# A transformer block in one program on one core: in the first round, q of the second group is projected along with k; the output projection goes by tile pairs; half of one beta moves to DVE; a weight split moves behind two exps

## The chip, the cores and the metric

The kernel runs on one core of a Trainium2 chip. The metric is device time in microseconds of one execution. Three runs of the kernel before took 497.28, 497.71 and 498.92 us (median 497.71).

The core has a matrix engine (PE; its weight loads are listed apart as PEld), a vector engine (DVE), a scalar engine (ACT), a further elementwise engine (POOL), and a queue that issues transfers (SP). Each works through its own instruction list in order, and they wait for each other by semaphores. PE writes to eight accumulation banks ("banks"); DVE and ACT read and write these, POOL does not.

## The reference

64 sequences of 64 tokens with 256 features pass one conditioned transformer layer and one conditioned layer norm. Every row of the condition `t` (64 numbers for each sequence) makes the gammas, betas and alphas.

```python
def _ada_rmsnorm(x, t, gamma_w, beta_w):
    return gamma * x * rsqrt(mean(x * x) + 1e-6) + beta      # gamma = t @ gamma_w.T, beta = t @ beta_w.T

def _attention(x, W_q, W_k, W_v, W_o):                        # 16 heads of 16
    q, k, v = split(x @ W_q.T), split(x @ W_k.T), split(x @ W_v.T)
    attn = softmax(scale * q @ k.T)
    return (attn @ v) @ W_o.T

x = x + a_alpha * _attention(_ada_rmsnorm(x, t, attn_gamma_w, attn_beta_w), W_q, W_k, W_v, W_o)
x = x + f_alpha * (silu(h @ gate_w.T) * (h @ hidden_w.T) @ out_w.T + out_b)   # h = _ada_rmsnorm(x, t, ffn...)
out = ((layernorm(x) * weight + bias) + tanh(t @ lin_w.T + lin_b)) * weight + bias
```

## The kernel before

The 4096 tokens are worked in eight groups (g = 0 to 7) of 512 tokens, which is four token tiles of 128. To get float32 accuracy, an operand is split in a high half and a low half: ACT rounds a copy (the high half), and DVE or POOL subtracts it from the original (the low half). A product is then made of three passes, high by high, low weight by high operand, high weight by low operand, over two halves of the 256 features, six matmuls in all (`passes`). The last two of the six need the low half of the operand.

The program is written by hand, one list for each engine, and each list has the same rounds: `first` (attention of group 0), `head(1)`, `main(1)`, `head(2)`, then a loop over `main(i)` and `head(i + 1)`, and `last(7)`. `main(g)` does the scores, softmax and output projection of group g between the eight feed-forward chunks of group g - 1; `head(g)` does k, v and q of group g and, between them, the transposes and the split of `x2` (the residual after attention) of group g - 1. While `first` runs, ACT and POOL also split the weights as they arrive (`cut_hi(n)`, `cut_lo(n)`).

The places that the change touches:

- `first` on ACT: `cut_hi(3)` stands before `exp(0, 0)` and `exp(0, 1)`, the first two of the four softmax exponentials of group 0. POOL's `cut_lo(3)` waits for `cut_hi(3)`.
- `o_proj(g)` on PE (L630): the output projection, 24 matmuls for the token tiles 0 to 3. Tiles 0 and 1 lie in bank 6, tiles 2 and 3 in bank 7. It waits for the high half of the attention output (`o_hi`), and, before the low passes, for its low half (`o_lo`). When tiles 0 and 1 are done it raises `op_mm`, and again after tiles 2 and 3; for each, DVE's `residual1` (L1230, L1232) does the two operations of a pair of tiles. DVE's `stats_x2` (L1112), `norm2` and the scaling to `x2n` (L1249) follow.
- `head(1)` on PE: k (`project_qk`, L470, 12 matmuls in banks 4 and 5), three of four tiles of v (L505), four filler matmuls (`warm_up`, L428), the eight transposes of `x2n` (L651), then q (L470) in the same banks 4 and 5, after ACT has evicted k (`k_ready`). k waits for the low half of `xs` (`xs_lo`, POOL L1442) at its fifth matmul.
- After the transposes, for each of two halves of the features: DVE multiplies by gamma (L1255), POOL adds beta (L1451), ACT makes the high half of `x2s` (L945), POOL the low half (L1456). `gate_hidden(0, 0)` on PE (L680) needs the high halves for its first eight matmuls and the low halves for its last four.
- DVE's four evictions of q (`q_out`, L1171) and ACT's four (`pair_q`, L883) take turns between the two banks of q. The scores of group 1 need both. The last tile of v is projected by `v_rest`, after the scores have begun.

```python
def head(g, ln=True):
    k_proj(g)
    v_proj(g)
    if not ln:
        warm_up(wqk[:, 0, 0], WARM_NORM, 0)
    transpose_x2(g - 1)
    if ln:
        ffn_out(g - 2, CH - 1)
    q_proj(g)
```

## Time and profile before

| | |
|---|---|
| profiled execution | 497.6 us, span 495.8 us |
| median of three runs | 497.71 us |
| PE matmul busy | 474.9 us (96%) |
| PE weight loads busy | 399.2 us (81%) |
| DVE busy | 376.2 us (76%) |
| POOL busy | 270.9 us (55%) |
| ACT busy | 241.3 us (49%) |

The span goes from the first to the last instruction that the profiler saw; the execution's own time is 1.8 us longer. Busy time of an engine is a mean over the first round, the six full rounds between, and the last one, which do not have the same limits. The ends of PE's matmuls are modelled, so where one engine waits for another the weight loads (PEld) tell more exactly when PE went on.

### The profile page before, as it was taken

What the parts mean: (1) busy time and instruction counts of PE and PEld (TensorE: products, weight loads), DVE (VectorE), ACT (ScalarE), POOL (GpSimd) and SP (SyncE); (2) the same over time, 40 slices, a digit from 0 to 9 for tenths busy, and PEclk for the clock granted to TensorE, in tenths of its full rate; (3) what the DMA queues carried; (4) which work ended last, traced back from release to release, by engine and by line L of the source; (5) the groups of instructions that cost most, each with busy time, mean ns of one, the idle gap of its engine ahead of it and who ended that gap; (6) DMA issues with size and microseconds to landing.
All of it is one profiled execution on the core that took longest, in us unless ns stands there. A gap on an engine that the chain in (4) does not pass through costs nothing.

```text
span 495.8 us, 11725 instructions
## 1 busy us (share of the span) xinstructions
PE 474.9 (96%) x4465; PEld 399.2 (81%) x4465; DVE 376.2 (76%) x778; ACT 241.3 (49%) x355; POOL 270.9 (55%) x179
## 2 busy tenths in 40 slices
PE   7888999999999999999999999999999999999990
PEld 4666778898879888898888988888888978888890
DVE  5879676578876889778876888777895798594636
ACT  3873754256452655437462654437562466323330
POOL 3267555644477543955468544764548445526471
PEclk9999999999999999999999999999999999999996
DMA  8573086302723054500942036410834014500131
GB/s 197 154 201 108 1 216 141 55 2 49 209 73 78 1 156 98 147 1 0 250 64 88 0 102 152 115 34 0 198 87 117 0 44 129 128 1 14 30 73 56
DMA packets 36058, 44.21 MB, mean 89 GB/s; under 512 B 3136, under 2 KB 31040, under 8 KB 36032
## 3 DMA queue, kind: packets, MB, share of 16 engines
q1 hardware_dynamic: 36032, 43.85, 34.7%
q8 instruction: 18, 0.29, 0.3%
q14 instruction: 8, 0.07, 0.0%
HBM read 35.18 MB, written 4.47 MB: 80 GB/s over the span
## 4 chain that ended last, share of the span: by engine, by line
PE 86%; DVE 6%; POOL 3%; ACT 3%; DMA 1%; issue 1%; DVEq 0%; SPq 0%; POOLq 0%
PE banks L680 33%; PE banks L699 18%; PE banks L470 9%; PE banks L576 6%; PE banks L505 4%; PE banks L630 4%; PE banks L594 3%; PE banks L599 3%; PE banks L581 1%; PE banks L539 1%; PE banks L428 1%; PE banks L651 1%; POOL hs L1490 1%; DMA work_c<-xn 1%; POOL wout L1495 0%
## 5 line engine op out<-in xcount | busy, mean ns | idle before, releaser
L680 PE MATMUL banks<-x2s,gh 128*128 128x512 f32 x768 | 190.5, 397 | 0.0
L680 PEld LDWEIGHTS banks<-x2s,gh 128*128 128x128 f32 x768 | 140.5, 188 | 30.3 <-ACT x2s L945 0.4
L1490 POOL TENSOR_TENSOR hs<-act_t,hs 128x512 fp32r<-128x512 f32 x64 | 82.2, 1286 | 147.2 <-ACT hs L924 114.1
L699 PE MATMUL banks<-wout,hs 128*128 128x256 f32 x768 | 104.6, 286 | 0.8 <-POOL hs L1490 0.8
L699 PEld LDWEIGHTS banks<-wout,hs 128*128 128x128 f32 x768 | 97.7, 188 | 6.2 <-POOL hs L1490 1.2
L924 ACT ACTIVATE hs<-act_t 128x512 fp32r<-128x512 f32 x64 | 40.3, 630 | 87.2 <-DVE act_t L1266 81.2
L1262 DVE SCALAR_TENSOR_TENSOR act_t<-act_t,banks 128x512 f32<-128x512 f32 x64 | 43.9, 686 | 43.8 <-ACT act_t L917 43.2
L917 ACT ACTIVATE act_t<-banks 128x512 f32<-128x512 f32 x64 | 38.1, 596 | 74.4 <-PE banks L680 71.2
L470 PE MATMUL banks<-xs,wqk 128*128 128x512 f32 x192 | 47.4, 395 | 2.5 <-POOL xs L1442 1.6
L1194 DVE RECIPROCAL work_c<-banks 128x512 f32<-128x512 f32 x14 | 47.0, 3355 | 3.0 <-PE banks L594 3.0
L1266 DVE SCALAR_TENSOR_TENSOR act_t<-act_t,banks 128x512 f32<-128x512 f32 x64 | 44.0, 687 | 5.7 <-PE banks L680 2.4
L470 PEld LDWEIGHTS banks<-xs,wqk 128*128 128x128 f32 x192 | 34.8, 188 | 10.6 <-POOL xs L1442 2.0
L1177 DVE TENSOR_REDUCE smax<-banks 128x16 bf16<-128x1024 f32 x32 | 37.5, 1217 | 4.4 <-PE banks L539 4.4
L576 PE MATMUL banks<-qpair,kpar 64*128 64x128 f32 x512 | 36.5, 282 | 0.4 <-DVE negmax L1183 0.4
L934 ACT ACTIVATE pt<-banks 128x1024 f32<-128x1024 f32 x32 | 31.9, 1020 | 8.0 <-PE banks L581 6.8
L576 PEld LDWEIGHTS banks<-qpair,kpar 64*128 64x128 f32 x512 | 31.2, 187 | 4.0 <-issue 3.1
L867 ACT ACTIVATE kpair<-banks,cst 128x1024 bf16<-128x1024 f32 x16 | 16.9, 1110 | 22.2 <-PE banks L470 22.2
L1446 POOL TENSOR_TENSOR os<-work_c,os 128x512 fp32r<-128x512 f32 x16 | 20.6, 1289 | 12.0 <-ACT os L940 12.0
L505 PE MATMUL banks<-wv,xs 128*128 128x256 f32 x192 | 26.1, 286 | 0.0
L505 PEld LDWEIGHTS banks<-wv,xs 128*128 128x128 f32 x192 | 24.4, 191 | 1.4
L1171 DVE TENSOR_SCALAR qpar<-banks,cst 128x512 bf16<-128x512 f32 x32 | 21.8, 744 | 4.7 <-PE banks L470 4.7
L1230 DVE TENSOR_TENSOR banks<-banks,row_aa 128x512 f32<-128x512 f32 x16 | 11.1, 695 | 18.7 <-PE banks L630 18.7
(125 smaller groups left out, 664.9 us busy)
## 6 DMA issues: line engine op xcount, KB each, us to landing
xtok<-x_in SPq DMA_DIRECT2D x8, 512.0 KB, 5.0
work_c<-xn SPq DMA_DIRECT2D x16, 256.0 KB, 3.6
xres<-x_in SPq DMA_DIRECT2D x8, 512.0 KB, 6.6
row_aa<-rows_dram SPq DMA_DIRECT2D x16, 256.0 KB, 6.6
row_af<-rows_dram SPq DMA_DIRECT2D x16, 256.0 KB, 7.2
row_b<-rows_dram SPq DMA_DIRECT2D x16, 256.0 KB, 5.9
shift<-rows_dram SPq DMA_DIRECT2D x16, 256.0 KB, 6.0
y<-final SPq DMA_DIRECT2D x7, 512.0 KB, 3.2
```

Of the source, the lines that this page charges most:

```text
L470: last = mm(banks[:, base + m, :], wqk[:, a, k, c:c + P], xs[:, b, k, :], start=(n == 0), stop=(n == 5))
L505: last = mm(banks[:, base + t // 2, D * (t % 2):D * (t % 2) + D], xs[:, a, k, P * t:P * t + P], wv[:, b, k, :], start=(n == 0), stop=(n == 5))
L576: mm(region(i, half), kpar[r, h, b], qpair[r, h, :, L * b:L * b + L], start=(i == 0), stop=False)
L680: last = mm(banks[:, base + part, :], gh[:, a, k, w:w + P], x2s[:, b, k, :], start=(n == 0), stop=(n == 5))
L699: last = mm(banks[:, t // 2, D * (t % 2):D * (t % 2) + D], hs[:, c % 2, b, P * t:P * t + P], wout[:, a, c, :], start=(c == 0 and a == b an ...
L917: nc.scalar.activation(act_t[:, c % 2, :], banks[:, base, :], ACT.Tanh, scale=0.5)\
L924: nc.scalar.activation(hs[:, c % 2, 0, :], act_t[:, c % 2, :], ACT.Copy).then_inc(h_hi, 1)
L1177: V.tensor_reduce(smax[:, :, 8 * n:8 * n + 8], banks[:, base:base + 2, :].rearrange("p a (x c) -> p a x c", c=L), AX.X, ALU.max).then_inc( ...
L1194: V.reciprocal(work_c[:, 0, :], banks[:, den_bank, :]).then_inc(o_steps, 1)
L1262: V.scalar_tensor_tensor(out=a, in0=a, scalar=1.0, in1=banks[:, base, :], op0=ALU.add, op1=ALU.mult).then_inc(h_steps, 1)
L1266: V.scalar_tensor_tensor(out=a, in0=a, scalar=0.5, in1=banks[:, base + 1, :], op0=ALU.mult, op1=ALU.mult).then_inc(h_steps, 1)
L1490: tt(hs[:, c % 2, 1, :], act_t[:, c % 2, :], hs[:, c % 2, 0, :].bitcast(F32), ALU.subtract)\
```

## The change

Five edits.

- ACT: `cut_hi(3)` stands behind `exp(0, 0)` and `exp(0, 1)`.
- PE, every group: `o_proj` does the high passes of tiles 0 and 1, then their low passes, then tiles 2 and 3. For group 0 the high passes of tile 2 also stand before the wait for the low half. One start flag now serves both tiles of a bank.
- PE, `head(1)` only: a new function `second_kq` projects k into banks 4 and 5 and q into banks 0 and 1, first the 16 high matmuls of both, then the eight low ones. v and the transposes follow, then five fillers in bank 5, once ACT has evicted k. `v_rest(1)` waits for DVE's evictions of q, since it writes to bank 0.
- DVE and POOL, group 0 only: the beta of the second feature half of x2 is added by DVE, right after its two gammas, and not by POOL.
- The readers of q of group 1 take it from bank 0.

```diff
-WARM_LOADS, WARM_LAST_MAX, WARM_MAX, WARM_OUTPUT, WARM_NORM = 3, 2, 5, 10, 4
+WARM_LOADS, WARM_LAST_MAX, WARM_MAX, WARM_OUTPUT, WARM_NORM = 3, 2, 5, 10, 5
...
+        def bank_of_q(g):
+            return 4 if rowed(g) else 0
...
                 if rowed(g):
                     pe.wait_ge(x3_steps, X3 * (g - 1))
+                else:
+                    pe.wait_ge(q_ready, 4 * g + 4)
                 project_v(-(V_EARLY // 2), range(V_EARLY, TT))
...
-                                  wo[:, a, k, :], start=(n == 0), stop=(n == 5))
+                                  wo[:, a, k, :], start=(n == 0 and t % 2 == 0), stop=(n == 5 and t % 2 == 1))
...
                 tile(0, range(4))
-                tile(2, range(4))
+                tile(1, range(4))
+                if not later(g):
+                    tile(2, range(4))
                 pe.wait_ge(o_lo, 2 * g + 2)
                 tile(0, range(4, 6))
-                tile(1, range(6)).then_inc(op_mm, 1)
-                tile(2, range(4, 6))
+                tile(1, range(4, 6)).then_inc(op_mm, 1)
+                tile(2, range(4 if not later(g) else 0, 6))
                 tile(3, range(6)).then_inc(op_mm, 1)
...
+            def second_kq():
+                pe.wait_ge(xs_hi, 2)
+                for low in range(2):
+                    for which, base, done in ((1, 4, k_mm), (0, bank_of_q(1), q_mm)):
+                        for m in range(G):
+                            c = D * which + P * m
+                            for n in ((4, 5) if low else range(4)):
+                                k, a, b = passes[n]
+                                if b and which:
+                                    pe.wait_ge(xs_lo, 2)
+                                last = mm(banks[:, base + m, :], wqk[:, a, k, c:c + P], xs[:, b, k, :],
+                                          start=(n == 0), stop=(n == 5))
+                        if low:
+                            last.then_inc(done, 1)
...
-                k_proj(g)
+            def head(g):
+                if rowed(g):
+                    k_proj(g)
+                else:
+                    second_kq()
                 v_proj(g)
-                if not ln:
-                    warm_up(wqk[:, 0, 0], WARM_NORM, 0)
                 transpose_x2(g - 1)
-                if ln:
+                if rowed(g):
                     ffn_out(g - 2, CH - 1)
-                q_proj(g)
+                    q_proj(g)
+                else:
+                    pe.wait_ge(k_ready, 4 * g + 4)
+                    warm_up(wqk[:, 0, 0], WARM_NORM, 5)
...
                 for k in range(KD):
-                    act.wait_ge(x2_beta, KD * g + k + 1)
+                    if later(g):
+                        act.wait_ge(x2_beta, KD * g + k)
+                    else:
+                        act.wait_ge((x2_beta, first_beta)[k], 1)
...
-                cut_hi(3)
                 exp(0, 0)
                 exp(0, 1)
+                cut_hi(3)
                 cut_hi(4)
...
+            def beta_first():
+                dve.wait_ge(x2_gamma, KD)
+                V.tensor_tensor(by_token(x2g[:, 1, :]), by_token(x2g[:, 1, :]), table(BF, 0, 1), ALU.add)\
+                    .then_inc(first_beta, 1)
...
                 gamma_x2(0)
+                beta_first()
                 q_out(1)
...
             def beta_x2(g):
-                for k in range(KD):
+                for k in range(KD if later(g) else 1):
```

The order on PE, from the output projection of group 0 (`wo,os`) over k (and, after the change, q) of group 1 (`xs,wqk`) and v (`wv,xs`) to the fillers and the first transposes of `x2n`. Before:

```order
L630 MATMUL banks<-wo,os 128x256 [waits o_hi,stage_lo,stage_hi]
L630 MATMUL banks<-wo,os 128x256 x7
L630 MATMUL banks<-wo,os 128x256 [waits o_lo]
L630 MATMUL banks<-wo,os 128x256 x15
L470 MATMUL banks<-xs,wqk 128x512 [waits xs_hi]
L470 MATMUL banks<-xs,wqk 128x512 x3
L470 MATMUL banks<-xs,wqk 128x512 [waits xs_lo] x2
L470 MATMUL banks<-xs,wqk 128x512 x6
L505 MATMUL banks<-wv,xs 128x256 [waits p_ready]
L505 MATMUL banks<-wv,xs 128x256 x17
L428 MATMUL banks<-wqk 128x512 x4
L651 MATMUL banks<-cst,x2n 128x128 [waits x2n_scaled]
```

The same place on PE after the change:

```order
L637 MATMUL banks<-wo,os 128x256 [waits o_hi,stage_lo,stage_hi]
L637 MATMUL banks<-wo,os 128x256 x11
L637 MATMUL banks<-wo,os 128x256 [waits o_lo]
L637 MATMUL banks<-wo,os 128x256 x11
L724 MATMUL banks<-xs,wqk 128x512 [waits xs_hi]
L724 MATMUL banks<-xs,wqk 128x512 x15
L724 MATMUL banks<-xs,wqk 128x512 [waits xs_lo] x4
L724 MATMUL banks<-xs,wqk 128x512 x4
L510 MATMUL banks<-wv,xs 128x256 [waits p_ready]
L510 MATMUL banks<-wv,xs 128x256 x17
L660 MATMUL banks<-cst,x2n 128x128 [waits x2n_scaled]
```

Twelve projections instead of eight stand before the wait for the low half of `os`, sixteen matmuls of k and q instead of four before the wait for the low half of `xs`, and the transposes follow v with no fillers between.

On ACT, from the last placement of v of group 0 (`vblk`) to its first split of the attention output (`os`). Before:

```order
L902 ACTIVATE vblk<-work_c 64x4x8x16 x2
L842 ACTIVATE gh<-x 128x1024
L934 ACTIVATE pt<-banks 128x2x4x128 x2
L842 ACTIVATE gh<-act_t 128x1024
L934 ACTIVATE pt<-banks 128x2x4x128 x2
L940 ACTIVATE os<-work_c 128x512
```

The same place on ACT after the change:

```order
L931 ACTIVATE vblk<-work_c 64x4x8x16 x2
L963 ACTIVATE pt<-banks 128x2x4x128 x2
L871 ACTIVATE gh<-x 128x1024
L871 ACTIVATE gh<-act_t 128x1024
L963 ACTIVATE pt<-banks 128x2x4x128 x2
L969 ACTIVATE os<-work_c 128x512
```

The split of a quarter of the gate weights (`gh<-x`) has changed places with the first two exps (`pt`).

## Rows read from the trace of the kernel before

**Rows 1.** The page's chain that ended last, share of the span by engine.

```profile
PE 86%; DVE 6%; POOL 3%; ACT 3%; DMA 1%; issue 1%; DVEq 0%; SPq 0%; POOLq 0%
```

**Rows 2.** Windows: stretch, length, busy time of each engine, clock, DMA share, GB/s.

```profile
115.00:172.00 57.00, 57.00 (x549) 48.54 (x548) 45.58 (x91) 28.81 (x44) 32.65 (x22) 1.00 0.34 89
```

**Rows 3.** Timeline, 28 to 45 us: start, length, engine, line, operation, count [idle before].

```profile
28.97 0.42 PE L581 MATMUL banks<-negmax,sel 64*128 64x128 bf16 x8
28.98 1.06 ACT L842 ACTIVATE gh<-x 128x1024 fp32r<-128x1024 f32 x1
...
29.94 1.92 ACT L934 ACTIVATE pt<-banks 128x1024 f32<-128x1024 f32 x2
...
30.14 0.42 PE L581 MATMUL banks<-negmax,sel 64*128 64x128 bf16 x8
...
41.37 1.29 POOL L1446 TENSOR_TENSOR os<-work_c,os 128x512 fp32r<-128x512 f32 x1 [0.30 <-ACT os L940]
41.40 1.01 PEld L630 LDWEIGHTS banks<-wo,os 128*128 128x128 f32 x8 [0.54 <-issue]
...
42.71 1.96 PEld L630 LDWEIGHTS banks<-wo,os 128*128 128x128 f32 x16 [0.30 <-POOL os L1446]
43.32 1.06 ACT L857 ACTIVATE xs<-xn 128x1024 fp32r<-128x1024 f32 x1
44.07 0.70 DVE L1230 TENSOR_TENSOR banks<-banks,row_aa 128x512 f32<-128x512 f32 x1 [0.78 <-PE banks L630]
```

**Rows 4.** Timeline, 47 to 57 us.

```profile
47.39 1.68 PEld L470 LDWEIGHTS banks<-xs,wqk 128*128 128x128 f32 x8 [2.01 <-POOL xs L1442]
...
49.11 2.33 PEld L505 LDWEIGHTS banks<-wv,xs 128*128 128x128 f32 x18
...
51.37 0.78 PEld L428 LDWEIGHTS banks<-wqk 128*128 128x128 f32 x4
...
52.19 1.02 PEld L651 LDWEIGHTS banks<-cst,x2n 128*128 128x128 f32 x8
...
53.38 1.29 DVE L1255 TENSOR_TENSOR x2g<-banks,tabs 128x512 f32<-128x512 f32 x2 [1.35 <-PE banks L651]
...
53.71 2.59 PEld L470 LDWEIGHTS banks<-xs,wqk 128*128 128x128 f32 x12 [0.50 <-ACT kpar L872]
...
54.15 2.04 POOL L1451 TENSOR_TENSOR x2g<-x2g,tabs 128x512 f32<-128x512 f32 x2 [6.81 <-DVE x2g L1255]
55.23 0.63 ACT L945 ACTIVATE x2s<-x2g 128x512 fp32r<-128x512 f32 x1 [0.86 <-POOL x2g L1451]
56.15 2.54 POOL L1456 TENSOR_TENSOR x2s<-x2g,x2s 128x512 fp32r<-128x512 f32 x2
...
56.91 2.40 PEld L680 LDWEIGHTS banks<-x2s,gh 128*128 128x128 f32 x11 [0.38 <-ACT x2s L945]
```

**Rows 5.** Timeline, 44 to 52 us, DVE and POOL alone.

```profile
44.98 2.36 POOL L1442 TENSOR_TENSOR xs<-xn,xs 128x1024 fp32r<-128x1024 f32 x1
...
46.74 0.87 DVE L1112 CUSTOM_DVE_ANT_0 x2n<-x 128x256 f32<-128x256 f32 x1
...
50.89 1.14 DVE L1249 TENSOR_SCALAR x2n<-x,nt 128x256 f32<-128x256 f32 x4
```

**Rows 6.** Timeline, 431 to 448 us, the last round.

```profile
431.26 2.95 PEld L630 LDWEIGHTS banks<-wo,os 128*128 128x128 f32 x24
...
433.60 0.70 DVE L1230 TENSOR_TENSOR banks<-banks,row_aa 128x512 f32<-128x512 f32 x1 [2.70 <-PE banks L630]
...
434.94 0.69 DVE L1230 TENSOR_TENSOR banks<-banks,row_aa 128x512 f32<-128x512 f32 x1
...
443.15 1.30 POOL L1490 TENSOR_TENSOR hs<-act_t,hs 128x512 fp32r<-128x512 f32 x1 [10.22 <-ACT hs L924]
...
447.76 0.54 PEld L699 LDWEIGHTS banks<-wout,hs 128*128 128x128 f32 x4 [0.51 <-POOL hs L1490]
```

**Rows 7.** Windows of PE's weight loads: stretch, length, busy, granted clock, DMA, GB/s.

```profile
45.00:48.40 3.40, 1.19 (x7) 1.00 0.00 0
```

More of the change, by code:

```diff
@@ L184, in build @@
         x2_gamma, x2_beta, x2s_hi, x2s_lo = map(sem, ("x2_gamma", "x2_beta", "x2s_hi", "x2s_lo"))
+        first_beta = sem("first_beta")
         tanh_ready, h_steps, h_hi, h_lo = map(sem, ("tanh_ready", "h_steps", "h_hi", "h_lo"))
@@ L702, in ffn_out @@
                 last.then_inc(out_mm, 1)
-            def head(g, ln=True):
-                k_proj(g)
+            def second_kq():
[17 more added lines that the diff above has]
+                    second_kq()
                 v_proj(g)
-                if not ln:
-                    warm_up(wqk[:, 0, 0], WARM_NORM, 0)
                 transpose_x2(g - 1)
-                if ln:
+                if rowed(g):
                     ffn_out(g - 2, CH - 1)
-                q_proj(g)
+                    q_proj(g)
+                else:
+                    pe.wait_ge(k_ready, 4 * g + 4)
+                    warm_up(wqk[:, 0, 0], WARM_NORM, 5)
             def first():
@@ L829, in _ @@
             first()
-            head(1, ln=False)
+            head(1)
             main(1)
@@ L875, in pair_q @@
             def pair_q(g):
-                base = 4 if later(g) else 0
+                base = bank_of_q(g)
                 act.wait_ge(q_mm, g + 1)
@@ L1163, in q_out @@
             def q_out(g):
-                base = 4 if later(g) else 0
+                base = bank_of_q(g)
                 dve.wait_ge(q_mm, g + 1)
```

## The prediction

> **What bounds the kernel now.** I read the chain of waits first [rows 1]: 86% of the chain that ended last is TensorE (PE), with 6% DVE, 3% POOL and 3% ACT. The windows then say where those other engines come in. From 115 to 172 us, one round of the steady loop, PE is busy 57.00 of 57.00 us at a granted clock of 1.00 [rows 2]; an edit that only makes DVE, ACT or POOL earlier there is worth nothing. So I went to the two ends of the program, where PE waits, with the timeline: the first round (28 to 60 us) and the last one (431 to 448 us). In the first round PE's weight loads stand idle 0.30 us for the low half of `os` in the output projection [rows 3], 2.01 us for the low half of `xs` in the k projection [rows 4], then run 4 filler matmuls, and stand 0.38 us for `x2s` before the first gate matmuls [rows 4]. In the last round they stand 0.51 us for a low half of `hs` [rows 6]. Only these can give time back.
>
> The profiled execution took 497.6 us, of which 495.8 is the span; the three runs have a median of 497.71. I sum against 497.6 and add the 0.1 at the end.
>
> **The change part by part.**
>
> *The weight split behind the two exps.* The split ran from 28.98 to 30.04, while the first block of scores was done at 30.14 - 0.75 = 29.39 (its negmax matmuls, 28.97 + 0.42) [rows 3]. The first exp started at 29.94, so it can start 0.5 earlier. The second needs the second block, done at 30.14 + 0.42 = 30.56, where the pair of exps (1.92 for two) was at 30.90 [rows 3]: 0.3 earlier, less a start delay, 0.25. The sums, reciprocals and `os` behind it wait for the second exp, so 0.25 is what the chain gets. What is late next: the split now ends near 32.65, and POOL's low half of it starts some 0.4 later. POOL stood idle 0.30 us for ACT right before its second `os` split at 41.37 [rows 3], and that split itself moves 0.25 forward with ACT; the idle covers most of the 0.4, so POOL's low half of `os` still comes about 0.2 earlier. Value 0.25, ends 0 (POOL takes it back) and 0.5.
>
> *Output projection, first group.* Before, 8 high matmuls at 41.40, a wait of 0.30, then 16 from 42.71 in 1.96 (0.1225 each) to 44.67 [rows 3]. Now 12 high ones stand ahead of the wait: from 41.15 they end at 41.15 + 12 x 0.1225 = 42.62, when the low half is there (it came at 41.37 + 1.29 = 42.66 and now comes some 0.2 earlier). So 24 matmuls end at 44.1, 0.55 earlier. The 16th, which releases DVE's first residual, is at 43.1 against 43.7, so DVE starts at 43.5 and not at 44.07 [rows 3]. But DVE does not keep this: its first sum of squares of x2 took 0.87 at 46.74 and ended, at 47.61, only when POOL's split (44.98 + 2.36 = 47.34) was through [rows 5]. POOL moves by about 0.2, so DVE's normalised x2, done at 50.89 + 1.14 = 52.03 [rows 5], comes 0.2 earlier, at about 51.8 (a low end of 0).
>
> *q along with k.* Before, PE did 4 k matmuls, waited, did 8 in 1.68 from 47.39, 18 v loads from 49.11 to 51.37, 4 fillers, then the transposes at 52.19, done at 53.21; q (12 in 2.59) came after them at 53.71 [rows 4]. Now 24 k and q matmuls stand first, 16 of them needing no low half. The high half of `xs` is there at 43.32 + 1.06 - 0.25 = 44.13 [rows 3], so they start at 44.2; the 16 end at 44.2 + 16 x 0.216 = 47.65, after the low half (47.34 less 0.2): the 2.01 us wait is filled. 24 x 0.216 = 5.2, 18 v 2.26, transposes 1.02: done at 52.7, against 53.21. The swap costs 2.6 of q and saves 1.6 to 2.0 of wait and 0.8 of fillers, about even; the gain of 0.5 is the earlier start. Ends: PE starts k no earlier than before (44.67), which leaves 0.1; and DVE's own end (51.8, plus the last two transposes 0.26, 52.1), 1.1. I take 0.5. k itself is done after 20 of the 24, at 48.5 and not 49.07, so its evictions on ACT are earlier too and stay hidden.
>
> *x2, its beta and the gate.* Everything from DVE's gamma at 53.38 moves by this 0.5. On top: POOL did two betas in 2.04 from 54.15, and its first `x2s` low half waited for the second, starting at 56.15 though its own high half was done at 55.23 + 0.63 = 55.86 [rows 4]. With one beta gone to DVE, POOL starts it at 55.92, a gain of 0.23, and the low halves (2.54) end 0.23 earlier; the gate's second low matmul waits for those. The high split of the second half followed POOL's second beta (54.15 + 2.04 = 56.19) and now follows the first split on ACT (55.86), a gain of 0.33, so the low half's 0.23 is what comes last. The added DVE instruction is 128x512, both inputs in SBUF; the nearest rows are POOL's at 1.02 and DVE's gamma at 0.645 each [rows 4]; I take 0.69. Queued behind it are the four q evictions of DVE; their input is ready after the 24 matmuls (49.4), so they start at about 55.3 and not after q's old end (53.71 + 2.59 = 56.3). They take turns with ACT's q evictions and end, I estimate, near 58.6, when the gate's 12 matmuls end (56.91 + 2.40 = 59.31 less 0.73): cover just enough. Then the added wait of PE's last v tile costs nothing.
>
> DVE's 0.87 us beside POOL's split [rows 5] shows that an operation of this kind can stand until POOL's is through. The Trainium skill says so as a rule ("SBUF — State Buffer", Who interferes with whom): a DVE tensor_tensor with both inputs in SBUF and a GpSimd operation that reads SBUF exclude each other. The trace agrees with it: the square sum ended 0.27 after POOL. By this, DVE's beta starts only when POOL's first beta is through (54.15 + 1.02 - 0.5 = 54.67) and ends at 55.3, 0.5 later than alone; ACT is busy with the first half until 55.36, so the sum stays as it is, at most 0.1 less.
>
> First round: 0.5 + 0.23 = 0.73, ends 0.3 and 1.3. The fillers move into the wait behind the transposes, where nothing is due.
>
> *Rounds 2 to 7.* The projection order gives nothing where PE is full [rows 2].
>
> *Last round.* PE's 24 start at 431.26 with no wait (2.95) [rows 6]. DVE's first residual waits for the 16th matmul, 433.60; now for the 12th, 0.49 earlier, 433.11. Its second pair needs the 24th in both: 434.21 plus the same lag of 0.38 = 434.59, against 434.94. So DVE's chain through the norm, the feed of chunk 5 and POOL's `hs` at 443.15 comes 0.35 earlier. POOL's queue (hs, two betas, hs) is what the 0.51 us wait of PE at 447.76 is for [rows 6]: it shrinks to 0.16. Value 0.35, ends 0 (the transposes behind a gate chunk of PE hold it) and 0.51 (the whole wait).
>
> Sum: 0.73 + 0.35 = 1.08. 497.6 - 1.1 = 496.5, and to the median 496.6.
>
> **The rivals.**
>
> *Even swap:* the k-q-v line on PE is the bound, the 0.25 of the exp is eaten by POOL's later low half, and the last round is held by PE's own transposes. For it: 24 + 18 + 8 matmuls stand in one line now. Against: POOL's idle before both `os` splits. Gain 0.3 + 0 to 0.1: 497.3.
>
> *All of it:* every term at its upper end, 1.3 + 0.51 = 1.8: 495.9. From a gain of 1.5 on it is told from no change. For it: the x2 transposes could start as soon as DVE's 51.8. Against: PE's line in front of them.
>
> *Slower, by the clock:* now PE stands from the transposes' end (52.7) to `x2s` (55.5) with only 5 fillers of 0.2 (1.0 busy of 2.8). If the granted clock fell to the lower of its two levels (1.2 for 2.4 GHz), each of the next 512-column matmuls would take 0.22 more; five of them eat the whole gain, and the 12 of the first gate chunk with 12 of the next cost 24 x 0.22 = 5.3: 497.7 + 4.2 = 501.9. Against it: from 45.00 to 48.40 PE loaded weights for 1.19 of 3.40 us and the clock stayed at 1.00 [rows 7].
>
> *It does not do what it says:* the added wait for q on the last v tile could put the q evictions on PE's path; they end at 58.6 where the gate ends, so at worst 0.3 of the first round goes, 496.9, inside the forecast.
>
> **How the numbers follow.** Forecast (gain 0.4 to 1.45) 0.60, even swap 0.14, all of it 0.20, slower 0.06. About 0.3% (1.5 us) is what a measurement of this kernel can tell from no change. So faster: 0.20 and 0.02 for a median that lies low, 0.22; within: 0.60 + 0.14 - 0.02 = 0.72; slower 0.06. The range goes from the upper ends of all terms, 495.9, to no gain with a median 0.3 high, 498.0 (the three runs before spread from 497.28 to 498.92, so a median of three can lie that far off).
>
> **What would show it.** The exps start near 29.45 and 30.6; no wait for `os` in the projection; one dense line of 24 k and q, 18 v and 8 transposes from 44.2 to 52.7; DVE's beta about 1 us long because of POOL; the first gate chunk's end 0.7 earlier; the loop 57.0 a round as before; and PE's wait at 447 shrunk to about 0.16. It is wrong if the k-q line waits for the low half of `xs`, if the granted clock falls after 53 us, or if PE's first gate matmuls wait for q.

## The result and the profile after

The kernel after takes 496.21 us (median of ten runs, 496.06 to 497.89), the kernel before 498.26 us in the ten runs beside it (497.16 to 498.92). The ratio over the runs compared is 0.9968 [0.9955, 0.9980], 0.32% faster (the medians alone would give 0.41%). In most kernels here the executions fall in two groups some 1.5 us apart, and half of the ten of before, but only two of the ten of after, lie in the upper one, so ratio and medians overstate the change: inside the lower group the medians are 497.35 and 496.21, 1.1 us or 0.23% apart, and I account with the profiled executions, which for these two kernels are both of that group.

The profiled execution of after took 496.21 us with a span of 494.4, against 497.6 and 495.8: 1.4 us less, or 0.28%. The chain that ended last, share of the span by engine, now reads, against [rows 1]:

```profile
PE 89%; DVE 5%; POOL 3%; ACT 1%; DMA 1%; issue 1%; DVEq 0%
```

Three points more of it are PE and two fewer ACT: less of the chain leads through the elementwise engines, and more of it is PE's own work. Where, the timeline of PE's weight loads in the first round tells (kernel after; start, length, engine, line, operation, count, idle before):

```profile
28.71 0.35 PEld L588 LDWEIGHTS banks<-negmax,sel 64*128 64x128 bf16 x8
...
41.02 2.91 PEld L637 LDWEIGHTS banks<-wo,os 128*128 128x128 f32 x24 [0.54 <-issue]
...
44.04 5.31 PEld L724 LDWEIGHTS banks<-xs,wqk 128*128 128x128 f32 x24
...
49.39 2.33 PEld L510 LDWEIGHTS banks<-wv,xs 128*128 128x128 f32 x18
...
51.67 0.90 PEld L660 LDWEIGHTS banks<-cst,x2n 128*128 128x128 f32 x8
...
53.09 0.99 PEld L433 LDWEIGHTS banks<-wqk 128*128 128x128 f32 x5 [0.52 <-ACT kpar L901]
...
55.32 0.19 PEld L689 LDWEIGHTS banks<-x2s,gh 128*128 128x128 f32 x1 [1.24 <-issue]
...
55.81 1.69 PEld L689 LDWEIGHTS banks<-x2s,gh 128*128 128x128 f32 x8 [0.30 <-ACT x2s L977]
...
57.87 0.53 PEld L689 LDWEIGHTS banks<-x2s,gh 128*128 128x128 f32 x3 [0.37 <-POOL x2s L1494]
...
60.01 2.63 PEld L689 LDWEIGHTS banks<-x2s,gh 128*128 128x128 f32 x12
```

The wait of 0.30 us inside the output projection [rows 3] and the one of 2.01 us inside k [rows 4] are gone: 24 projections, 24 of k and q, 18 of v and 8 transposes stand in one line from 41.02 to 51.67 + 0.90 = 52.57, against 53.21. What took the place of the waits stands behind the line: five fillers, then 1.24 us without a load until ACT's first high half of `x2s` is there, then the gate, which waits twice more, for ACT's second high half and for POOL's low half. Its first chunk ends at 57.87 + 0.53 = 58.40, against 56.91 + 2.40 = 59.31 [rows 4].

The last round (kernel after, same columns):

```profile
430.30 2.95 PEld L637 LDWEIGHTS banks<-wo,os 128*128 128x128 f32 x24
...
432.15 0.70 DVE L1262 TENSOR_TENSOR banks<-banks,row_aa 128x512 f32<-128x512 f32 x1 [2.22 <-PE banks L637]
...
433.50 0.70 DVE L1262 TENSOR_TENSOR banks<-banks,row_aa 128x512 f32<-128x512 f32 x1
...
443.71 3.15 PEld L708 LDWEIGHTS banks<-wout,hs 128*128 128x128 f32 x24
```

DVE's first residual comes 1.85 us after PE's first projection, where it took 2.34 [rows 6], and the 24 loads that PE broke with a wait of 0.51 us for POOL's `hs` at 447.76 [rows 6] now follow each other for 3.15 us.

Four distances between rows of PE's weight loads split the whole span, and the same four are read from every kernel below. A is from the first `negmax,sel` load after 28 us to the first load of the output projection of group 0, B from there to the second gate chunk of group 0 (the rows at 41.02 and 60.01 above), C from there to the first load of the last output projection (430.30), D from there to the end of the span.

| kernel | median us | ratio to before | profiled span | A | B | C | D |
|---|---|---|---|---|---|---|---|
| before | 498.26 | | 495.8 | 12.54 | 19.52 | 370.34 | 64.5 |
| after | 496.21 | 0.9968 [0.9955, 0.9980] | 494.4 | 12.31 | 18.99 | 370.29 | 64.1 |
| before, new projection order only | 497.31 | 0.9995 [0.9985, 1.0005] | 496.4 * | 12.50 | 19.52 | 370.34 | 64.1 |
| after, old projection order | 497.00 | 0.9987 [0.9973, 1.0000] | 495.1 | 12.30 | 19.18 | 370.29 | 64.5 |
| after, q not along with k | 497.68 | 0.9996 [0.9981, 1.0010] | 495.1 | 12.31 | 19.33 | 370.53 | 64.0 |
| after, beta on POOL | 496.76 | 0.9983 [0.9969, 0.9998] | 494.8 | 12.31 | 19.27 | 370.38 | 64.0 |
| after, split before the exps | 496.55 | 0.9983 [0.9971, 0.9995] | 494.7 | 12.50 | 19.03 | 370.39 | 64.0 |
| after, beta read from a bank | 496.43 | 0.9968 [0.9954, 0.9982] | 495.8 * | 12.30 | 19.01 | 370.29 | 64.0 |
| after, a weight split in POOL's idle time | 497.81 | 1.0009 [0.9997, 1.0021] | 496.1 | 12.30 | 20.56 | 370.28 | 64.0 |
| after, no fillers | 497.63 | 0.9991 [0.9978, 1.0004] | 495.7 | 12.30 | 20.36 | 370.16 | 64.0 |
| after, another split earlier | 495.89 | 0.9962 [0.9949, 0.9974] | 493.8 | 12.31 | 19.01 | 369.61 | 64.1 |
| after, more fillers at the start | 496.25 | 0.9958 [0.9944, 0.9973] | 494.4 | 12.31 | 19.01 | 370.36 | 64.0 |
| all that paid, and more | 495.18 | 0.9936 [0.9922, 0.9951] | 493.3 | 12.30 | 18.65 | 369.57 | 64.0 |

The spans with * are of executions in which PE's clock fell before 20 us (last section), ahead of A; their A to D stand beside the others. Ratios go against the runs of before on the same chip; medians of different rows can come from different chips. Spans have one decimal, so D is good to 0.1. For the split before the exps the median and ratio are those of ten runs, and the span and distances are from a second profile of the same kernel.

Before to after: A 0.23, B 0.53, C 0.05, D 0.44, together 1.25. The other 0.15 of the 1.4 lies ahead of A, where the change has no instruction on PE: the row at 28.71 stood at 28.86. I count it to the loading of the first data, which is not shown, since this front moves from kernel to kernel (28.71 to 28.95 in the executions without *).

### The profile page after: what moved, and what is told of

The parts are those of the page before. It is cut to its first block, busy times and chain, and to the rows that moved or that the text cites. A ratio compares the mean times of both kernels' runs of the same rounds, so it can differ in the third digit from the quotient of the medians.

```text
span 494.4 us, 11722 instructions
## 1 busy us (share of the span) xinstructions
PE 474.1 (96%) x4466; PEld 399.3 (81%) x4466; DVE 377.0 (76%) x779; ACT 241.9 (49%) x355; POOL 270.0 (55%) x178
## 4 chain that ended last, share of the span: by engine, by line
PE 89%; DVE 5%; POOL 3%; ACT 1%; DMA 1%; issue 1%; DVEq 0%
PE banks L689 36%; PE banks L708 19%; PE banks L475 8%; PE banks L583 6%; PE banks L510 5%; PE banks L637 5%; PE banks L601 3%; PE banks L606 3%; POOL gh L1533 1%; PE banks L546 1%; DVE smax L1209 1%; PE banks L660 1%; PE banks L588 1%; PE banks L724 1%; DMA xtok<-x_in 1%
## 5 line engine op out<-in xcount | busy, mean ns | idle before, releaser
L475 PE MATMUL banks<-xs,wqk 128*128 128x512 f32 x168 | 41.2, 394 | 0.7 <-ACT xs L882 0.7
L475 PEld LDWEIGHTS banks<-xs,wqk 128*128 128x128 f32 x168 | 30.5, 188 | 7.3 <-ACT xs L882 1.0
L637 PE MATMUL banks<-wo,os 128*128 128x256 f32 x192 | 24.3, 282 | 0.1
```

Of the source, the lines that this page charges most:

```text
L475: last = mm(banks[:, base + m, :], wqk[:, a, k, c:c + P], xs[:, b, k, :], start=(n == 0), stop=(n == 5))
L637: last = mm(banks[:, 6 + t // 2, D * (t % 2):D * (t % 2) + D], os_[:, b, k, P * t:P * t + P], wo[:, a, k, :], start=(n == 0 and t % 2 == 0 ...
```

## The experiments

### The new order of the output projection alone, and everything but it

Theory: the order is worth nothing in the first round as long as PE then waits for POOL's `xs`, and all of the last round's gain. The first of the two is before with this edit alone; the second is after with the edit taken back.

```diff
-                                  wo[:, a, k, :], start=(n == 0), stop=(n == 5))
+                                  wo[:, a, k, :], start=(n == 0 and t % 2 == 0), stop=(n == 5 and t % 2 == 1))
...
                 tile(0, range(4))
-                tile(2, range(4))
+                tile(1, range(4))
+                if not later(g):
+                    tile(2, range(4))
                 pe.wait_ge(o_lo, 2 * g + 2)
                 tile(0, range(4, 6))
-                tile(1, range(6)).then_inc(op_mm, 1)
-                tile(2, range(4, 6))
+                tile(1, range(4, 6)).then_inc(op_mm, 1)
+                tile(2, range(4 if not later(g) else 0, 6))
```

> The kernel before with only the new order of the output projection. Theory (the steps of the prediction): nothing in the first round, because k still waits for the low half of xs, which POOL ends at 47.34, and DVE's sum of squares still waits for POOL; second gate chunk's weight loads as before, 60.9 (give or take the start of the run, 0.15). Nothing in the loop. 0.35 to 0.5 in the last round, PE's wait of 0.51 for hs gone. Span 495.3. Rival (the order also buys the 0.3 of the wait for os in the first round): 60.6 and a span of 495.0. Rival (all of the gain comes from it): 494.4.

> The changed kernel with the old order of the output projection. Theory: in the first round PE waits some 0.3 for the low half of os again, and the dense line of k, q, v and transposes starts and ends 0.3 later; in the last round the 0.47 are lost: 0.75 slower than the changed kernel, span 495.15. Rival (the first-round gain does not need it): only the last round's 0.47, span 494.9.

With the order alone, B is 19.52, as before: the projection has lost its wait, and k waits for what the projection gained. PE's weight loads in that kernel (timeline):

```profile
42.46 2.91 PEld L630 LDWEIGHTS banks<-wo,os 128*128 128x128 f32 x24 [0.54 <-issue]
45.48 0.76 PEld L470 LDWEIGHTS banks<-xs,wqk 128*128 128x128 f32 x4
48.44 1.70 PEld L470 LDWEIGHTS banks<-xs,wqk 128*128 128x128 f32 x8 [2.19 <-POOL xs L1444]
```

The wait before the fifth load of k was 2.01 us [rows 4] and is 2.19. D falls from 64.5 to 64.1 with this edit alone. Taken back from after, the order gives D back whole (64.5) and B by 0.19:

```profile
42.40 1.96 PEld L637 LDWEIGHTS banks<-wo,os 128*128 128x128 f32 x16 [0.29 <-POOL os L1482]
44.29 5.31 PEld L722 LDWEIGHTS banks<-xs,wqk 128*128 128x128 f32 x24
```

The line starts 44.29 - 41.10 = 3.19 after the projection and not 44.04 - 41.02 = 3.02. In the last round the 24 loads of the feed-forward output stand in one line with the order alone (445.74, 3.14 us), and with the order taken back the wait for POOL's `hs` is there again, 0.52 us at 447.07. So the last round's gain is this edit's and no other's. In the first round it pays only together with other edits; that it is the swap of q, which fills the wait behind the projection, is argued and not run by itself. I had expected 0.3 there; it is 0.19.

### Everything but q along with k

```diff
...
-                if rowed(g):
-                    k_proj(g)
-                else:
-                    second_kq()
+                k_proj(g)
                 v_proj(g)
+                if not rowed(g):
+                    warm_up(wqk[:, 0, 0], 4, 0)
                 transpose_x2(g - 1)
                 if rowed(g):
                     ffn_out(g - 2, CH - 1)
-                    q_proj(g)
-                else:
-                    pe.wait_ge(k_ready, 4 * g + 4)
-                    warm_up(wqk[:, 0, 0], WARM_NORM, 5)
+                q_proj(g)
```

The readers of q go back to bank 4 with it, and the added wait of the last v tile goes.

> The changed kernel with k, v, four fillers, transposes and then q in group 1, as before; all else as changed. Theory (the swap is near even, the gain of the line is its earlier start): k waits for the low half of xs until about 47.0, transposes end at about 52.8 instead of 52.57, q follows until about 55.9, and the end of the first gate chunk comes 0.25 to 0.4 later: span 494.7 to 494.8. Rival (filling the wait of 2.0 us is the main gain): 0.8 or more later, span 495.2 or more.

```profile
44.25 0.77 PEld L475 LDWEIGHTS banks<-xs,wqk 128*128 128x128 f32 x4
47.20 1.69 PEld L475 LDWEIGHTS banks<-xs,wqk 128*128 128x128 f32 x8 [2.18 <-POOL xs L1474]
...
52.00 1.02 PEld L658 LDWEIGHTS banks<-cst,x2n 128*128 128x128 f32 x8
53.53 2.59 PEld L475 LDWEIGHTS banks<-xs,wqk 128*128 128x128 f32 x12 [0.50 <-ACT kpar L895]
56.16 2.74 PEld L687 LDWEIGHTS banks<-x2s,gh 128*128 128x128 f32 x12
```

These are PE's weight loads. A wait of 2.18 us is back and B has grown by 0.34 only: 0.25 of it to the end of the transposes (53.02 - 41.22 = 11.80 here against 52.57 - 41.02 = 11.55), 0.09 behind them. What holds the gate is another thing than in after: q waits 0.50 us for ACT's eviction of k and ends at 56.12, and the gate follows it without a wait. After the swap PE's time from the transposes to the gate holds fillers and nothing, where it held q.

C is 0.24 longer here than in after, and that is the edit's too. The evictions of q come later: ACT begins its last two at 58.03 and the activation of the first gate chunk behind them, at 59.19, 0.29 after the end of the gate's loads (58.90), where in after it begins at 58.41, 0.01 after their end. With that ACT's and DVE's work on the chunk is late, and ACT's last weight split behind it: POOL's half of that split starts at 66.50 and not at 65.72, 0.78 later where the second gate chunk is 0.54 later, and PE's wait for `hs` in round 1 is 0.87 us and not 0.66. In before the activation began 0.06 after the gate's loads, because the gate itself ended later; the eviction of q is late only once the other edits have moved the gate. So taking the swap back costs 0.34 in B and 0.24 in C, 0.58; the span of 495.1 lies between the two that were expected.

### Everything but the beta on DVE

```diff
                 gamma_x2(0)
-                beta_first()
                 q_out(1)
...
-                for k in range(KD if later(g) else 1):
+                for k in range(KD):
```

ACT's wait goes back to the count of POOL's betas.

> The changed kernel with both betas of group 0 on POOL. Theory: POOL's first low half of x2s starts after the second beta, 55.55 instead of 55.29, so the gate chunk's last low matmuls and all behind it come 0.25 later: span 494.65. Rival (the high half of the second half is what the gate waits for): 0.5 later, 494.9. Rival (DVE's beta cost as much as it saved): no difference, 494.4.

```profile
55.45 0.19 PEld L689 LDWEIGHTS banks<-x2s,gh 128*128 128x128 f32 x1 [1.24 <-issue]
56.39 2.38 PEld L689 LDWEIGHTS banks<-x2s,gh 128*128 128x128 f32 x11 [0.75 <-ACT x2s L974]
```

The gate (PE's weight loads) now waits 0.75 us for the second high half from ACT, which waits for POOL's second beta, and no longer for POOL's low halves: 0.28 lost in B. That is the size that the theory gave (0.25), but the wait is the rival's: not the later low half, but the second high half holds the gate.

### Everything but the split behind the exps

```diff
-                exp(0, 0)
-                exp(0, 1)
                 cut_hi(3)
+                exp(0, 0)
+                exp(0, 1)
```

> The changed kernel with the weight split ahead of the two exps again. Theory: the second exp ends 0.24 later, and the projection, k and q and all behind come 0.24 later: span 494.65. Rival (POOL's later low half of the weights eats it): no difference, span 494.4.

The profiled execution of that kernel had the clock drop of the last section and a weight that came late, so the stages are read from a second profile of the same kernel.

> The same kernel as the one with the weight split back ahead of the exps, since that one's profiled execution had the low clock at 14 to 17 us and a late weight load, and its stages can't be read. Theory: from the first block of scores to the output projection 0.24 longer than in the changed kernel, and nothing given back by the second gate chunk: span 494.65.

On ACT the split is back in front of the exps, and PE waits for them (timeline of the second profile, ACT and PE's weight loads):

```profile
28.89 1.06 ACT L871 ACTIVATE gh<-x 128x1024 fp32r<-128x1024 f32 x1
29.85 1.92 ACT L963 ACTIVATE pt<-banks 128x1024 f32<-128x1024 f32 x2
...
30.91 0.16 PEld L618 LDWEIGHTS banks<-pt,cst 128*32 128x32 f32 x8 [0.56 <-ACT pt L963]
```

A is 12.50 and not 12.31, B to D as in after but for C, 0.10 longer, near what C moves by without an edit in it (0.07 with the fillers at the start). The table makes it plainer: A is 12.50 to 12.54 in the three kernels with the split first and 12.30 or 12.31 in the ten with the exps first. The edit is worth 0.19 to 0.23, and B does not give it back (19.03 against 18.99).

### DVE's beta with one input from a bank

Theory: DVE's beta takes 1 us because it and POOL's beta exclude each other, and ACT hides it. Here DVE's second gamma stays in its accumulation bank, and the beta reads it there.

```diff
-                V.tensor_tensor(by_token(x2g[:, 1, :]), by_token(x2g[:, 1, :]), table(BF, 0, 1), ALU.add)\
+                V.tensor_tensor(by_token(x2g[:, 1, :]), by_token(banks[:, 7, :]), table(BF, 0, 1), ALU.add)\
...
-                    V.tensor_tensor(by_token(x2g[:, k, :]), by_token(banks[:, 6 + k, :]), table(GF, g, k), ALU.mult)\
+                    o = by_token(banks[:, 6 + k, :])
+                    V.tensor_tensor(o if not later(g) and k else by_token(x2g[:, k, :]), o, table(GF, g, k), ALU.mult)\
                         .then_inc(x2_gamma, 1)
```

> The changed kernel, where the gamma of the second half of x2 of group 0 leaves its result in its bank and DVE's beta reads it there, so it has one input in SBUF and not two. Theory (two SBUF inputs made it wait for POOL's beta, which ACT hid): the beta takes 0.69 and not 1.04 us, and nothing behind it moves by more than 0.05; span 494.4. Rival (that wait is on the path): the first gate chunk ends 0.3 earlier, span 494.1. Rival (there was no such wait): the beta still takes 1.0.

POOL's and DVE's beta in after:

```profile
53.51 1.04 POOL L1489 TENSOR_TENSOR x2g<-x2g,tabs 128x512 f32<-128x512 f32 x1 [6.52 <-DVE x2g L1292]
54.06 1.04 DVE L1286 TENSOR_TENSOR x2g<-x2g,tabs 128x512 f32<-128x512 f32 x1
```

and with the input from the bank:

```profile
55.00 1.04 POOL L1490 TENSOR_TENSOR x2g<-x2g,tabs 128x512 f32<-128x512 f32 x1 [6.52 <-DVE x2g L1293]
55.56 0.69 DVE L1286 TENSOR_TENSOR x2g<-banks,tabs 128x512 f32<-128x512 f32 x1
```

Beside the same POOL instruction the beta is 0.35 us shorter once one of its inputs is no longer in SBUF, and B stays where it was (19.01). That an input in SBUF is not slower by itself is shown by the kernel of the last experiment, where DVE adds a beta with both inputs in SBUF while POOL stands idle (to 55.06):

```profile
53.62 0.69 DVE L1374 TENSOR_TENSOR x2g<-x2g,tabs 128x512 f32<-128x512 f32 x1
```

Both halves of the theory hold: POOL's instruction held DVE's up, and the path did not need the time.

### A weight split of POOL moved into its idle time

POOL stands idle for 6.52 us before its beta (row at 53.51 above). If that time is free, the low half of a weight (2.4 us) can be made there. If POOL excludes DVE's sums of squares, the whole normalisation of x2 moves.

```diff
                 cut_lo(6)
                 xs_split(1)
+                cut_lo(7)

             def main(g, ln=True):
                 f = g - 1
-                if not later(f):
-                    cut_lo(7)
```

> The changed kernel, where POOL's low half of a weight quarter (2.4 us, two inputs in SBUF) stands before the beta of x2, in time that POOL is idle (47.0 to 53.5), and not behind its x2 split. Theory (DVE operations with two SBUF inputs and POOL's exclude each other): the sums of squares or the small steps of DVE's norm stand up to 2.4 us, x2n and the transposes come 1.0 to 2.4 later, span 495.4 to 496.8. Rival (they share without loss): transposes at 51.7 as in the changed kernel, POOL 2.4 us earlier behind, span 494.4 or up to 0.3 less.

```profile
44.81 2.41 POOL L1480 TENSOR_TENSOR xs<-xn,xs 128x1024 fp32r<-128x1024 f32 x1
...
46.22 1.28 DVE L1144 CUSTOM_DVE_ANT_0 x2n<-x 128x256 f32<-128x256 f32 x1
47.18 2.58 POOL L1533 TENSOR_TENSOR wout<-row_b,wout 128x1024 fp32r<-128x1024 f32 x1
...
47.43 2.62 DVE L1144 CUSTOM_DVE_ANT_0 x2n<-x 128x256 f32<-128x256 f32 x1
...
53.37 0.99 PEld L660 LDWEIGHTS banks<-cst,x2n 128*128 128x128 f32 x8 [1.38 <-DVE x2n L1281]
```

DVE's second sum of squares, 0.41 us alone, takes 2.62 and ends 0.29 after POOL's split. The first one was already 1.28 long, beside `xs`. PE's transposes wait 1.38 us for DVE, B is 1.57 longer, and the kernel is no faster than before. POOL's idle time there was not free: it lay beside DVE's part of the path.

### No fillers behind the transposes

The rival "slower, by the clock", made to happen: `warm_up` behind the transposes is left out, the rest is after.

```diff
                 else:
                     pe.wait_ge(k_ready, 4 * g + 4)
-                    warm_up(wqk[:, 0, 0], WARM_NORM, 5)
```

> The changed kernel without the five fillers behind the x2 transposes of group 0. Theory: PE stands some 2.7 us with nothing, less than in the stretch at the front of the program where the clock has been seen to fall, the granted clock stays at 1.00 and the time is the changed kernel's, 496.2. Rival (the slower case of the prediction): the granted clock falls to 0.50 after 53 us in some executions or all, 1 to 4 us longer.

Windows of PE's weight loads without the fillers (stretch, length, busy time and count, granted clock, DMA share, GB/s):

```profile
53.00:55.00 2.00, 0.00 (x0) 1.00 0.00 0
55.00:57.00 2.00, 1.05 (x6) 1.00 0.00 0
57.00:58.00 1.00, 0.78 (x3) 0.57 0.00 0
58.00:59.00 1.00, 0.77 (x3) 0.50 0.00 0
59.00:60.00 1.00, 0.33 (x1) 0.50 0.00 0
60.00:61.00 1.00, 0.86 (x18) 0.73 0.00 0
```

and the same stretches with them, in after:

```profile
53.00:55.00 2.00, 0.86 (x5) 1.00 0.00 0
55.00:57.00 2.00, 1.20 (x7) 1.00 0.00 0
57.00:58.00 1.00, 0.54 (x5) 1.00 0.00 0
58.00:59.00 1.00, 0.60 (x13) 1.00 0.00 0
```

I had expected the clock to stay; the rival came. With nothing on PE from 53 to 55 us the clock still stood at 1.00 from 55 to 57, when the gate had begun (55.49), fell after 57 to 0.50, which is 1.2 GHz, and was back at 1.00 from 61: the larger part of the gate's twelve matmuls ran through it. B is 1.37 longer, none of the ten runs took less than 497.35 us, and the kernel stands level with before. The five fillers, 0.99 us of weight loads for products that nothing reads, carry the gain of the change.

### Another split earlier on ACT

In round 1 of after PE still waits 0.66 us for POOL's `hs` (second row), because POOL makes the last weight split at 65.72, when it comes in from ACT (first row):

```profile
65.72 2.41 POOL L1533 TENSOR_TENSOR wout<-x2c,wout 128x1024 fp32r<-128x1024 f32 x1 [3.23 <-ACT wout L871]
...
69.42 0.53 PEld L708 LDWEIGHTS banks<-wout,hs 128*128 128x128 f32 x4 [0.66 <-POOL hs L1528]
```

```diff
                 cut_hi(7)
                 xs_split(1)
+                cut_hi(8)
...
                 hidden_hi(f, 1)
-                if not later(f):
-                    cut_hi(8)
                 feed(f, 2)
```

> The changed kernel, where ACT's high half of the last weight quarter is made in ACT's idle time right after the split of xs (about 46 to 47) and not in the feed of chunk 1. Theory (the wait of 0.66 that PE has for hs at 69.4 is POOL's low half of that quarter, which started late for ACT): POOL's low half starts at about 62.5 instead of 65.7, the wait goes, span 493.75. Rival (something else is due just as late there): span 494.4.

```profile
62.53 2.40 POOL L1532 TENSOR_TENSOR wout<-x2c,wout 128x1024 fp32r<-128x1024 f32 x1
...
67.73 1.61 PEld L708 LDWEIGHTS banks<-wout,hs 128*128 128x128 f32 x12
```

POOL's split comes 3.19 us earlier and the twelve loads of PE follow each other. C falls by 0.68, the whole wait: behind it nothing was late, unlike the 2 us in k. The span, 493.8, is 0.6 below after's.

### More fillers at the start

Fillers to hold the clock in the second place where it falls, at 13.8 us (last section): four behind the first k matmul of group 0.

```diff
                         if not later(g) and which and m == 0 and n == 1:
+                            warm_up(wqk[:, 0, 0], 4, 1)
                             pe.wait_ge(xs_hi, 1)
```

> The changed kernel with four fillers behind the first k matmul of group 0, where PE waits 1.0 us at 12.9 for the second half of xs. In about three of ten executions of every kernel so far the granted clock stood at 0.50 from about 13.8 to 17 us, and those took 1.6 us more. Theory (the light work of PE ahead of it lets the clock fall): with the fillers those executions become rare, and the usual time stays at 496.2. Rival (it falls by something else): three of ten as before.

None of its six runs was one of the longer ones. But none of the six of the kernel below did either, which has no such fillers, while of before's it was 8 of 17 and of the kernel without fillers 2 of 10. A to D are those of after. Six runs cannot decide it, and it stays open.

### All that paid, and more

After, with the earlier split of above. Besides: both betas of group 0 on DVE (the second gamma stays in its bank), none on POOL, after one of DVE's evictions of q; the last tile of v in bank 4, between the transposes and three fillers; the first gate chunk by feature halves; and on ACT one eviction of q ahead of the splits of x2, with the copy of v's last tile between the two splits. Part of the edit:

```diff
-                gamma_x2(0)
-                beta_first()
-                q_out(1)
+                q_out(1, ((0, 0),))
+                for k in range(KD):
+                    dve.wait_ge(x2t_mm, 2)
+                    o, d = by_token(banks[:, 6 + k, :]), by_token(x2g[:, k, :])
+                    V.tensor_tensor(o if k else d, o, table(GF, 0, k), ALU.mult).then_inc(x2_gamma, 1)
+                    dve.wait_ge(x2_gamma, k + 1)
+                    V.tensor_tensor(d, o if k else d, table(BF, 0, k), ALU.add).then_inc(first_beta, 1)
+                q_out(1, ((0, 1), (1, 0), (1, 1)))
...
                     pe.wait_ge(k_ready, 4 * g + 4)
-                    warm_up(wqk[:, 0, 0], WARM_NORM, 5)
+                    project_v(3, range(V_EARLY, TT))
+                    warm_up(wqk[:, 0, 0], 3, 5)
...
-                for k in range(KD if later(g) else 1):
+                for k in range(KD if later(g) else 0):
```

> The changed kernel with the earlier high half of the last weight quarter, and in group 1: DVE adds both betas of x2 (the first from SBUF while POOL is idle, the second from its bank) and evicts a quarter of q before its gammas; ACT evicts a quarter of q before the x2 splits; the first gate chunk runs its four matmuls on the first feature half before the four on the second; the last tile of v is projected behind the transposes, into bank 4, and not after the scores. Theory (in the first round the way from the x2 transposes through gamma, beta and the splits sets the gate, and behind it DVE's and ACT's q evictions and v): the first gate chunk ends 0.4 earlier, the second starts 0.5 to 0.6 earlier than in the changed kernel, PE's wait for hs at 69 stays away: span 493.1 to 493.3, 495.0 us. Rival (the evictions of q are the end of that way): second gate chunk no earlier than in the kernel with only the weight quarter moved, span 493.8.

495.18 us, 0.9936 [0.9922, 0.9951]: faster than before, and all six runs (495.11 to 495.36) lie below the ten of after. C gave its 0.7 as above. B gave 0.34 where I had expected 0.5 to 0.6:

```profile
56.37 1.70 PEld L692 LDWEIGHTS banks<-x2s,gh 128*128 128x128 f32 x8 [0.51 <-ACT x2s L981]
...
59.68 1.46 PEld L692 LDWEIGHTS banks<-x2s,gh 128*128 128x128 f32 x7 [0.80 <-DVE act_t L1310]
```

The first gate chunk ends at 58.07, 0.33 before that of after, and with v's last tile moved forward PE now waits 0.80 us for DVE's feed of that chunk. So the gain of B is only that of the gate; the 0.7 us of v's tile went into the new wait.

## Why the prediction was right or wrong

The forecast was 496.6 with a range of 495.9 to 498.0, and the median came to 496.21: inside, 0.4 lower than the forecast. Of the 0.4, 0.15 is the front of the program, which no edit touches and which I count as chance, 0.1 is what I had added for the median, and the rest is in the terms. The likeliest of the three cases, within 0.3%, was missed by a hair in the ratio (0.32%, interval 0.20% to 0.45%) and met in the profiled executions (0.28%) and in the lower group (0.23%). Point by point:

- *The split behind the exps.* Predicted 0.25, measured 0.23 in A; without the edit 0.19 comes back. The exps start at 29.28 and 30.45, which with the 0.15 of the front are the 29.45 and 30.6 of the prediction.
- *Output projection, first group.* Predicted as a line without a wait, DVE's residual at 43.5; it was at 43.32 and the wait is gone. That DVE does not keep the gain held too: its first sum of squares starts at 45.99 instead of 46.74 [rows 5], takes 1.28 instead of 0.87 and ends behind POOL's `xs` again, 0.29 behind it (row below), with 0.27 before. The Trainium skill ("SBUF — State Buffer", Who interferes with whom) has the rule that a DVE instruction with two SBUF inputs contends with a GpSimd instruction that reads SBUF; the square sum reads x twice, and here and with POOL's split beside it (2.62 us) the traces agree.

```profile
44.59 2.39 POOL L1480 TENSOR_TENSOR xs<-xn,xs 128x1024 fp32r<-128x1024 f32 x1
...
45.99 1.28 DVE L1144 CUSTOM_DVE_ANT_0 x2n<-x 128x256 f32<-128x256 f32 x1
```

- *q along with k.* Predicted from 44.2 to 52.7 in one line; it stood from 44.04 to 52.57. Of the 0.5 there, 0.49 is what came when the 0.15 ahead of A is left out. Taken back alone, the swap moves that place by 0.25; the rest is that of the split and the projection, which the line lets through. What the prediction gave no price is ACT's side of the swap: with q's evictions earlier ACT is free when the first gate chunk ends, and without that 0.24 of what the other edits gain is lost in round 1.
- *x2, its beta and the gate.* Predicted 0.23, and the gate's first chunk 0.73 earlier; it was 0.91 earlier, 0.76 without the 0.15, so 0.27 on top of the 0.49. The 0.23 was luck in part: it is the gain of POOL's low half alone, but in the kernel before the gate waited for ACT's second high half (0.38 us [rows 4], and 0.75 in the run with the beta back on POOL), and only after the edit for POOL's low half (0.37), so what counts is the distance between two different waits. DVE's beta was 1.04 us long because of POOL and hidden by ACT, as worked out and as the beta from a bank shows. That DVE's evictions of q end just in time held: they end at 56.95 + 1.41 = 58.36, the gate at 58.40, and PE's idle time between the gate and the scores is 0.36 us, as it was before (0.37).
- *Rounds 2 to 7.* Nothing predicted, 0.05 measured in C. From 72 to 430 us PE is busy 358.00 of 358.00 us in both.
- *Last round.* This is the term that was mis-sized: 0.35 predicted, 0.44 in D (0.48 by the end of the loads in the row at 443.71, when the 0.96 that came before them is left out). The step that failed is "its second pair needs the 24th in both: 434.21 plus the same lag of 0.38". DVE's second residual started at 433.50, 0.25 behind the last load of the projection (430.30 + 2.95 = 433.25) and 1.35 behind DVE's first, where before it was 1.34 [rows 6]: it followed DVE's own work, and PE was no longer the bound. The lag of 0.38 was read where DVE stood idle; where it is busy to the end, at most 0.25 of it was left.
- *The rivals.* "Even swap" fell with A and B. "All of it" did not come either: the 1.25 us of the change lie between its 1.8 and my 1.08. "Slower, by the clock" did not happen, but I had dismissed it on the wrong ground. I argued from [rows 7], where PE was busy 1.19 of 3.40 us and the clock stayed; the idle part of that stretch was 2.01 us [rows 4]. Without the fillers PE's loads are idle for 2.76 us behind the transposes, and there the clock fell. The two stretches differ also in what stands ahead of the idle time (matmuls of 512 columns there, eight transposes of 128 here), so the length of the idle time alone is not shown to decide it. So the rival hung on five instructions of the change itself, and its price, 1.37 us instead of the 5.3 I had given it, would have brought the kernel back to before and not to 501.9. "It does not do what it says" did not come: the gate waits for `x2s` and not for q.
- *Single prices do not add up.* Taken back one at a time, the edits cost B 0.19, 0.34 and 0.28, together 0.81, though all of them gave B 0.53, and q along with k another 0.24 in C, which gained 0.05; and the projection order alone gave it nothing. They stand in one chain, so each is worth its price only while others are there.

## What to carry to other kernels

A filled wait is worth what the next wait behind it lets through, not its length: the swap that filled 2.0 us in the k projection was worth 0.34 in the first round and 0.24 behind it, and 0.66 us gave its whole length where nothing behind it was late. Idle time of POOL beside DVE work with two SBUF inputs is not free: 2.4 us of POOL's work put there cost 1.57 us. Before a change takes work out of a place where PE stood busy, see what holds the granted clock there afterwards, and leave fillers if nothing does: five of 0.2 us were worth 1.37 us of that round here.

## What the runs showed of the hardware that I had not expected

The granted clock also falls early in the program, while DMA brings in the first data and weights, in some executions and not in others of the same kernel: with the split before the exps it stood at 0.50 from 13.8 to 17 us in the one profile (7 matmuls) and at 1.00 in the other (14). With DMA at full share, PE was busy throughout in both of these windows (stretch, length, busy time of PE, PEld, DVE, ACT and POOL with counts, granted clock, DMA share, GB/s), first in the execution of the kernel with the beta from a bank, whose edit comes only at 54 us:

```profile
13.80:17.00 3.20, 3.20 (x8) 2.52 (x9) 3.08 (x10) 2.05 (x2) 1.28 (x1) 0.50 1.05 370
```

and then in after:

```profile
13.80:17.00 3.20, 3.20 (x14) 2.57 (x15) 3.20 (x10) 2.46 (x3) 1.29 (x1) 1.00 1.01 357
```

8 matmuls instead of 14 in the same time, and the output projection of group 0 starts at 42.51 instead of 41.02: 1.5 us. It goes with the longer runs: of the 79 runs of before that stand beside the experiments, the 26 that took 498.8 us or more have a mean granted clock of 0.987 or 0.988, and the 53 others, of 498.0 or less, 0.990 to 0.993. What decides it between executions of one kernel is not settled; a change measured by medians of few runs can look 1.5 us better or worse through it.

The second thing is the size of the exclusion between DVE and POOL on small instructions. A square sum of 0.41 us took 0.87, 1.28 or 2.62 us and ended 0.27 to 0.29 us behind POOL's end each time, and the beta of 0.69 took 1.04 and ended 0.55 behind it (55.10 against 54.55). So behind POOL's end stands nearly the length that the instruction has alone, 0.12 to 0.14 less: the length in a row says when POOL was through, and not what the instruction costs. The row shows no idle time and no releaser for it.
